# Spreading the split queries into the head tiles by SBUF-to-SBUF transfers instead of GpSimd casts

## The diff under test

GpSimd's `place_q` goes. SyncE issues eight transfers of 32 rows x 2 KB in each stage, two for each head, from `qs` into `qz`, after the load of the stage's last turn. VectorE, before it writes `qs` again, and TensorE, before it reads a new `qz`, wait for the transfers' semaphore. The first two stages are still placed by ScalarE.

```diff
+        q_moved = sem("q_moved")
+        MOVED = 2 * HS * 16
 # sync
+            def place_q(c, s):
+                sp.wait_ge(q_low, s + 1)
+                for h in range(HS):
+                    r = slice(ROWS * h, ROWS * (h + 1))
+                    o = slice((ROWS * h + P // 2) % P, (ROWS * h + P // 2) % P + ROWS)
+                    sp.dma_start(qz[c % STAGES][h][r, :].bitcast(F32), qs[r, :].bitcast(F32)).then_inc(q_moved, 16)
+                    sp.dma_start(qz[c % STAGES][h][o, :].bitcast(F32), qs[r, :].bitcast(F32)).then_inc(q_moved, 16)
             for u in range(LEAD):
+                if u == LEAD - 1:
+                    place_q(2, 2)
                 store(0, u)
...
                     store(b, n + LEAD)
                     load(b, n + LEAD - 1)
+                    if n % TB == TB - 1:
+                        place_q(n // TB + 3, STAGES * b + n // TB + 3)
 # gpsimd
-            def place_q(c, h, s):
-                pool.wait_ge(q_low, s + 1)
...
-                nc.gpsimd.tensor_copy(qz[c % STAGES][h][r, :], qs[r, :].bitcast(F32)).then_inc(q_split, 1)
...
-                nc.gpsimd.tensor_copy(qz[c % STAGES][h][o, :], qs[r, :].bitcast(F32)).then_inc(q_other, 1)
...
-                    heads = {3: range(2), 0: range(2, HS)}.get(i, ())
-                    if heads:
-                        pool.wait_ge(masked, UNITS * b + m + 1)
-                    for h in heads:
-                        s = c + 3 if i else c + 2
-                        place_q(s, h, STAGES * b + s)
-                        pool.wait_ge(q_other, HS * (STAGES * b + s) + h + 1)
 # vector, split_q
-                if not (isinstance(s, int) and s == 0):
+                if isinstance(s, int) and s in (1, 2):
                     dve.wait_ge(q_other, HS * s)
+                elif not isinstance(s, int):
+                    dve.wait_ge(q_moved, MOVED * s - MOVED * 2)
 # tensor
                     if ie == 0:
-                        pe.wait_ge(q_split, HS * (STAGES * b + ce + 1))
-                        pe.wait_ge(q_other, HS * (STAGES * b + ce + 1))
+                        pe.wait_ge(q_moved, MOVED * (STAGES * b + ce - 1))
```

More of the change, by code:

```diff
@@ L323, in split_k @@
                     nc.gpsimd.tensor_tensor(k[lo, :], xk[hi, :], k[hi, :].bitcast(F32), ALU.subtract).then_inc(k_split, 1)
-            def place_q(c, h, s):
-                pool.wait_ge(q_low, s + 1)
[L328 to L332, removed]
-                nc.gpsimd.tensor_copy(qz[c % STAGES][h][r, :], qs[r, :].bitcast(F32)).then_inc(q_split, 1)
-                pool.wait_ge(q_split, HS * s + h + 1)
-                pool.sem_inc(hold, 1)
-                nc.gpsimd.tensor_copy(qz[c % STAGES][h][o, :], qs[r, :].bitcast(F32)).then_inc(q_other, 1)
             def mask(i, n):
@@ L353, in _ @@
             pool.wait_ge(masked, 2)
-            for h in range(2):
-                place_q(2, h, 2)
-            pool.wait_ge(q_other, 2 * HS + 2)
             with nc.Fori(0, BATCH, engines=[mybir.EngineType.Pool], hint_back_edge=True) as b:
```

## What the kernel has to compute

```python
x = x + tanh(g_xattn[0]) * xattn(layernorm(x), ctx, ctx, ...)
# xattn:
q = (einsum('bsd,ed->bse', query, Wq) + bq).reshape(B, S, 16, 16).transpose(0, 2, 1, 3)
k, v = ...                                        # the same way, from ctx
QEr  = einsum('bhsd,ld->bhsl', q, Er)
Srel = skew(QEr)                                  # row r is shifted by r
attn = (einsum('bhsd,bhtd->bhst', q, k) + Srel) / sqrt(16)
attn = softmax(where(causal, attn, -inf))
out  = einsum('bhst,bhtd->bhsd', attn, v)
...
x = x + tanh(g_ffn[0]) * ffn(layernorm(x), ...)
```

## The kernel as it stood

| | |
|---|---|
| time, median of 3 runs | 1354.52 us (1350.31 to 1356.43) |
| the profiled execution's own time, and its span | 1348.66 us, 1346.9 us |
| PE / DVE / ACT / POOL busy in the span | 90% / 76% / 53% / 46% |
| casts of the queries, L333 and L336, on POOL | 130 each, first at 61.4, last at 723.4 us |
| L333 busy, mean of one | 79.5 us, 611 ns |
| 1024 KB loads `R<-rel`, issue to landing | 6.0 us |
| DMA in 300 to 500 us: share, rate | 0.76, 264 GB/s |

### One profiled run, no edit

The page is one execution under the profiler, slowest core; times in us unless marked ns, Lnnn a source line. Parts: engine busy times, 40 slices in busy tenths (PEclk is TensorE's granted clock), DMA queues, the critical chain, the costliest instruction groups (busy, mean ns, idle before and its releaser), DMA issues. The chain is left out here.

```text
span 1346.9 us, 32212 instructions
## 1 busy us (share of the span) xinstructions
PE 1207.2 (90%) x8286; PEld 844.4 (63%) x8287; DVE 1029.5 (76%) x2800; ACT 714.2 (53%) x1485; POOL 615.6 (46%) x806
## 2 busy tenths in 40 slices
PE   3699999999999999999995697999999999999995
PEld 2477777777877777878774454445555555555552
DVE  4588888888788887888886347878888777777774
ACT  1776776777767767767773534442223333333332
POOL 2255555565555555555652011777513334334433
PEclk9899999999999999999997898999999999999998
DMA  6567778668677687776775734336733333333332
GB/s 175 167 236 273 258 249 289 240 247 297 238 270 266 240 288 249 263 276 239 268 277 179 246 125 145 124 128 205 206 62 56 57 55 55 55 55 55 55 58 28
DMA packets 109147, 244.16 MB, mean 181 GB/s; under 512 B 25176, under 2 KB 68960, under 8 KB 100672
## 3 DMA queue, kind: packets, MB, share of 16 engines
q1 hardware_dynamic: 91136, 210.18, 46.9%
q0 software_dynamic: 17984, 33.67, 11.5%
HBM read 128.62 MB, written 115.18 MB: 181 GB/s over the span
## 5 line engine op out<-in xcount | busy, mean ns | idle before, releaser
L1495 PE MATMUL ph<-W,xT 128*128 (+1 forms) x824 | 390.5, 597 | 0.0
L396 ACT ACTIVATE S<-S,low 128x128 f32<-128x128 f32 (+3 forms) x515 | 288.9, 561 | 172.5 <-DVE low L507 165.2
L514 DVE COPY PT<-pT 128x512 f32<-128x512 f32 (+1 forms) x352 | 224.9, 639 | 84.1 <-PE pT L680 79.6
L507 DVE CUSTOM_DVE_ANT_0 S<-pK,R 128x128 f32<-128x128 f32 (+3 forms) x516 | 242.3, 479 | 5.7 <-PE pK L672 3.6
L672 PE MATMUL pK<-kz,qz 128*128 128x128 f32 (+3 forms) x516 | 198.8, 391 | 23.7 <-DVE low L507 23.7
L680 PE MATMUL pT<-ident,S 128*128 128x128 f32 x1280 | 203.1, 278 | 7.2 <-ACT S L396 3.7
L1044 POOL DMA_INDIRECT out_dram<-y,add_idx x71 | 116.3, 1638 | 204.1 <-DMA out_dram<-y,add_idx 130.4
L1495 PEld LDWEIGHTS ph<-W,xT 128*128 128x128 f32 x824 | 141.9, 192 | 100.9 <-issue 100.9
L390 ACT ACTIVATE E<-pE 128x512 f32<-128x512 f32 (+1 forms) x364 | 198.6, 547 | 7.5 <-PE pE L666 4.6
L1210 DVE TENSOR_TENSOR u<-ph,B 128x512 f32<-128x512 f32 x206 | 140.4, 688 | 65.6 <-PE ph L1495 58.1
L680 PEld LDWEIGHTS pT<-ident,S 128*128 128x128 f32 x1280 | 145.7, 141 | 36.3 <-issue 19.8
(11 more groups left out here) (168 smaller groups left out, 1833.4 us busy)
## 6 DMA issues: line engine op xcount, KB each, us to landing
rel<-E SPq DMA_DIRECT2D x33, 1024.0 KB, 4.8
R<-rel SPq DMA_DIRECT2D x33, 1024.0 KB, 6.0
rel<-E SPq DMA_DIRECT2D x33, 768.0 KB, 4.0
R<-rel SPq DMA_DIRECT2D x33, 768.0 KB, 6.6
rel<-E SPq DMA_DIRECT2D x33, 512.0 KB, 3.2
R<-rel SPq DMA_DIRECT2D x33, 512.0 KB, 4.8
scratch<-in_L_ffn_w_dram SPq DMA_DIRECT2D x40, 256.0 KB, 3.7
xrow<-slot_rows SPq DMA_DIRECT2D x71, 128.0 KB, 2.0
```

The source lines that it names most:

```text
L396: nc.scalar.activation(s, s, ACT.Exp, bias=low[i][:, h:h + 1], scale=-1.0).then_inc(expd, 1)
L507: nc.vector.tensor_tensor_reduce(out=S[i][:, h, :], in0=pK[h % 2][:, 0:WIDTH[i]], in1=R[i][:, h, :], scale=-SCALE, scalar=-MASKED, op0=ALU ...
L514: nc.vector.tensor_copy(PT[n % 2][:, h:h + len(hs), 0:i + 1, :], place(n, h)[:, 0:len(hs) * (i + 1), :].rearrange("p (h j) q -> p h j q", ...
L1495: return nc.tensor.matmul(ph[k][:], xT[k][:, c, :], W13[:, e, c, at:at + F2], start=(c == 0), stop=(c == KD - 1))
```

## On the chip

New time over old: 1.0257, so slower.

The changed kernel takes 1386.94 us (1382.05 to 1388.44), the kernel before beside it 1352.41 us: a ratio of 1.0257 (95% interval 1.0231 to 1.0283), 34.5 us slower. 1353 us were forecast, 1343 to 1366.

What follows compares the result with a forecast made beforehand. TensorE and VectorE, handing score tiles to each other, were taken to set attention's pace; casts removed gain nil and added transfers fit the slack, so the sum is 0 us: 1353 us, range 1343 to 1366.

Steps and rivals of the forecast that it cites:

- the casts were off the path: In each attention stage, GpSimd's two casts of about 0.6 us per head, 4.9 us, lie off the path; gain nil.
- The slack: Tightest mask the transfers touch, the widest unit's, ends at 339.42; its first score starts at 342.53: 3.1 us of slack.
- The issue time: Eight issues on SyncE, 8 x 0.32 = 2.6 us, end near 335.0, ahead of the store at 336.09.
- The bytes: 0.52 MB per stage take 1.6 us at 333 GB/s; the next stretch, DMA engines 52% busy, has room.
- The way named for a slower end: Transfers hold up relative-score loads 5 us; VectorE waits 1.9 us in each of 32 stages: +61 us, 1415 us; chance 0.19.

## Afterwards

### Why the prediction was wrong

The main cause: eight transfers were put on SyncE's queue right ahead of the store of one unit's products and, behind it, the load of the narrowest unit's relative scores (a unit is 128 queries, the narrowest has 128 keys). That load came later, GpSimd waited for it in a mask, and behind the mask, in GpSimd's program, stood the split of the next stage's keys, which TensorE needs about 16.4 us after the split of the queries. With the split of the keys put ahead of the mask, and all transfers kept where they were, the kernel took 1348.4 us instead of 1386.9; with the transfers issued behind that load it took 1352.7 us (1352.4 before the change).

**That the casts were off the path: right.** The prediction gave their removal no gain. With casts and transfers both left out the kernel took 1351.4 us, 0.9996 of the time before. (It set the casts against a stage of about 24 us; 32 stages took 659.5 us, 20.6 us each. No term of its sum uses this.)

**The slack: the step that failed.** The prediction took 3.1 us, from the end of the widest unit's mask to the first score that reads it, as the tightest slack that the transfers touch. That slack held: after the change VectorE waits for no mask. But the load that hurt was the narrowest unit's, and what stands behind its mask on GpSimd was not looked at: the split of the keys (in the stage traced, mask at 339.37 and split from 340.25). Before the change that split was done 14.6 us after the split of the queries in one stage and 15.9 us in the stage before it, so the slack was 1.9 and 0.5 us. After the change the trace puts 15 waits of TensorE, 22.6 us in all, down to the keys, and with two more that end the same 0.33 us after the split it is 26.8 us.

**The issue time: mis-sized.** Forecast were 8 x 0.32 = 2.6 us, done ahead of the next store. An SBUF-to-SBUF transfer took 0.59 us to issue, whether of 32 rows or of one, eight of them 4.9 us (326.95 to 331.90). From 332.40, where the prediction lets them start, 4.9 us end at 337.3, behind the store at 336.09 and not ahead of it. In the stage traced after the change the next `E` was ready at 331.29 and its store went out at 333.15. The Trainium skill, "DMA: Bandwidth & Descriptors", section "Issuing engines are not separate DMA queues", calls the sequencer's time to start a DMA usually small relative to the DMA itself. Here that is so for one transfer, 0.59 us against 4.5 us to landing, but not for eight in a row ahead of a store that is due.

**The context load: not seen.** Once in four stages SyncE also loads 512 KB of the next context. In one such stage of the kernel before it was issued 3.73 us ahead of the store; the eight issues pushed it to 0.56 us ahead. The eight stages with this load make up 22.9 of the 36.0 us that attention grew by (165.8 to 188.7 us). With transfers of one row in the same place the kernel took 1375.6 us: the eight stages took 191.8 us, the other 24 494.1 (493.7 before). With the context load moved behind the narrow unit's load the kernel took 1370.5 us, and with transfers of one row besides 1352.4 us: the issue time costs by what it displaces, not by itself.

**The bytes: mis-sized, and room in the wrong place.** Forecast were 1.6 us of the DMA engines in each stage, to be taken up by a half idle stretch behind. They took about 2.4 us (85.6% of the queue's time with transfers against 73.9% without, at nearly the same pace), and room later did not help the load next in the queue: the narrowest load landed in 4.5 us, 3.5 before. With the context load out of the way full transfers still cost 18.3 us, and transfers of one row 0.3 us.

**The clock: not in the sum.** Of the 36.0 us, 24.9 are TensorE's idle time and 11.1 the same 6159 matmuls running longer. Some 6 of the 11.1 us (an estimate) stand behind four waits for the keys of 2.07 to 3.52 us. Behind the one of 2.81 us the granted clock was 0.68 over 5.34 us, and four transposes took 1.12 us instead of 0.65; behind one of 2.11 us it stayed at 1.00. The Trainium skill, "TensorE: Matmul & The Clock Gate", section "What's actually happening", tells of an idle level of 1.2 GHz and a busy one of 2.4 GHz. The trace agrees: within that stretch the granted clock was 0.50 from 347.19 to 348.31, and it was 1.00 up to the wait's end. What made the rest longer, up to 0.3 us in a stage, stays open.

**The way named for a slower end** was near in kind: held-up loads of the relative scores. It expected VectorE to wait 1.9 us in every stage, 61 us in all; in fact TensorE waited, 17 times.

### What to carry to other kernels

Before a transfer is put on a queue, ask what stands next on that queue, what waits for it, and what stands behind that waiter on its own engine; the slack that counts is the least along the whole line, taken over several stages and not one. Work that needs nothing from a load (here the split of the keys) should stand ahead of the instruction that waits for the load. A transfer with a stage to spare belongs behind the loads that are due: here one unit later cost nothing.

### What the runs showed of the hardware

An SBUF-to-SBUF transfer took SyncE 0.59 us to issue, against 0.32 us for the stores and loads of 256 to 1024 KB; 1 row and 32 rows took the same, so the cost isn't the bytes. The 64 KB transfers landed in 4.5 us behind a 1024 KB load and in 2.0 us one unit later. From the end of GpSimd's split of the keys to the transposes that waited for it lay 0.33 us (once 0.37).
